# A two-layer decoder on one core: attentions with one more pipeline stage, the window mask on VectorE, and loops written out

## What was changed

All three `heads_attention` stages get one more period: the normalisation of a sequence and its turn move to a period of their own, and several operations move within a period. In l0a the second of the two mask products goes; GpSimd sets the hidden weights to zero after the exponential (`affine_select`). In l1a both mask products go: VectorE adds the mask while it takes the negative maximum, for each head's 128 columns by itself (`tensor_tensor_reduce`), and sets hidden weights to zero after the exponential by a minimum with a table of 0 and 2 (`zero_hidden`). In l1x the rotated queries and keys are scaled ahead of the last of the four maxima, and the input's turn uses another PSUM bank. The product with the values waits for the zeroed weights in l0a and l1a. `pipeline` has no loop any more: in every stage that uses it, all periods are written out. The experts' weights are split into high and low halves in two parts, after l0a and after l0x, where both were done after l0a.

```diff
 def pipeline(eng, body, depth, turn=2, count=B):
 
-
-
-    last = count + depth - 1
-    head = 1 + turn if turn > 2 else 2 * turn
-    steady = (count - head) // turn * turn
-    for t in range(head):
-        body(t, t % turn, lambda s, t=t: 0 <= t - s < count)
-    with eng.Fori(head, head + steady - turn + 1, turn) as t:
-        for i in range(turn):
-            body(t + i, (head + i) % turn, lambda s: True)
-    for t in range(head + steady, last):
+    for t in range(count + depth - 1):
         body(t, t % turn, lambda s, t=t: 0 <= t - s < count)
...
-    SC, PV = 3, 4
+    XN, PR, QK, SC, PV = 1, 2, 3, 4, 5
...
-        xn_tp = turn_bank[:, 0:D]
+        xn_tp = (vm_bank if late else turn_bank)[:, 0:D]
...
-                        if mask is None and j == 3:
+                        if (mask is None or mask_by_dve) and j == 3:
                             last.then_inc(scores_done, 1)
-                if mask is not None:
+                if mask is not None and not mask_by_dve:
                     for g in range(HG):
                         pe.matmul(score_banks[g][:], k.ident_bf[:],
                                   mask[:, None, :].broadcast_to([P, 4, S]), start=False, stop=True,
                                   skip_group_check=True).then_inc(scores_done, 1)
 
             def scores_turned(b, par):
-                for g in range(HG):
-                    pe.wait_ge(max_done, 4 * b + g + 1)
-                    if mask is not None:
-                        pe.matmul(score_banks[g][:], mask[:],
-                                  k.ident_bf[:, None, :].broadcast_to([P, 4, S]), start=True, stop=True,
-                                  skip_group_check=True)
+                pe.wait_ge(max_done, 4 * b + 4)
                 for j in range(4):
                     for g in range(HG):
                         c, _, half = head_rows(group_heads(g)[j])
                         strip = slice(32 * g, 32 * g + 32)
                         pe.matmul(score_banks[g][:, j * S:(j + 1) * S],
                                   k_t[strip, par, half, c, :], q_t[strip, par, c, :],
-                                  start=mask is None and j == 0, stop=True, skip_group_check=True)
+                                  start=j == 0, stop=True, skip_group_check=True)
...
-                pe.wait_ge(exp_done, 4 * b + 4)
+                pe.wait_ge(exp_done if mask is None else zeroed, 4 * b + 4)
...
             def body(t, phase, live):
-                par, other, sc = phase % 2, (phase - 1) % 2, (phase - SC) % 2
                 if live(SC):
-                    scores(t - SC, sc)
+                    scores(t - SC, (phase - SC) % 2)
                 if live(PV):
-                    weighted_values(t - PV, phase % 4)
-                if live(1):
-                    project_qk(t - 1, other)
+                    weighted_values(t - PV, (phase - PV) % 4)
+                if live(XN):
+                    turn_x(t - XN, (phase - XN) % 2)
+                if live(PR):
+                    project_qk(t - PR, (phase - PR) % 2)
                 if live(PV):
                     turn_o(t - PV)
-                if live(2) and late:
-                    turn_qk(t - 2)
+                if live(QK) and late:
+                    turn_qk(t - QK)
                 if live(SC):
                     turn_max(t - SC)
-                    scores_turned(t - SC, sc)
+                    scores_turned(t - SC, (phase - SC) % 2)
                     add_max(t - SC)
-                if live(0):
-                    turn_x(t, par)
                 if live(PV):
                     turn_o_n(t - PV)
-                if live(1):
-                    project_v(t - 1, other)
+                if live(PR):
+                    project_v(t - PR, (phase - PR) % 2)
                 if live(PV):
                     project_out(t - PV)
-                if live(1) and rotated and not late:
-                    turn_qk(t - 1)
+                if live(PR) and rotated and not late:
+                    turn_qk(t - PR)
             pipeline(pe, body, PV + 1, 4)
...
+            def head_max(b, g):
+                dve.wait_ge(scores_done, 4 * b + g + 1)
+                waits(dve, parts_done, b)
+                if mask_by_dve:
+                    for j in range(4):
+                        last = dve.tensor_tensor_reduce(
+                            masked[:, g, j, :], score_banks[g][:, j * S:(j + 1) * S], mask,
+                            -1.0, -2 * NEG, ALU.add, ALU.min, neg_max[:, g, j:j + 1])
+                    last.then_inc(max_done, 1)
+                else:
+                    dve.tensor_reduce(neg_max[:, g, :],
+                                      score_banks[g][:].rearrange("p (j s) -> p j s", j=4),
+                                      axis=AX.X, op=ALU.max, negate=True).then_inc(max_done, 1)
+
+            def max_parts(b):
+                dve.wait_ge(max_done, 4 * b + 4)
+                waits(dve, max_p_done, b)
+                dve.tensor_copy(neg_max_parts[:, :, 0:4], neg_max[:]).then_inc(high_done, 1)
+                dve.wait_ge(high_done, b + 1)
+                dve.tensor_tensor(neg_max_parts[:, :, 4:8], neg_max[:],
+                                  neg_max_parts[:, :, 0:4].bitcast(F32), ALU.subtract
+                                  ).then_inc(parts_done, 1)
+
+            def zero_hidden(b, g):
+                dve.wait_ge(exp_done, 4 * b + g + 1)
+                dve.tensor_tensor(probs_t[:, g, :, :], probs_t[:, g, :, :],
+                                  keep[:, None, :].broadcast_to([P, 4, S]), ALU.min
+                                  ).then_inc(zeroed, 1)
+
             def body(t, phase, live):
-                par, other = phase % 2, (phase - 1) % 2
+                par, xp = phase % 2, (phase - XN) % 2
                 if isinstance(t, int) and t == 0:
                     dve.memset(neg_max_parts[:].bitcast(F32), 0.0)
                     dve.memset(v[:], 0.0).then_inc(v_ready, 1)
                     dve.wait_ge(v_ready, 1)
                     dve.memset(v[:, :, :, HD:HD + 1], 1.0).then_inc(v_ready, 1)
+                if live(XN):
+                    b = t - XN
+                    dve.wait_ge(norm.rstd_done, b + 1)
+                    waits(dve, xn_tp_done, b - 1)
+                    dve.tensor_scalar(xn[:, xp, :], seq(x, b), norm.mean_var[:, xp, 0:1],
+                                      norm.rstd[:, xp, :], ALU.subtract, ALU.mult
+                                      ).then_inc(xn_done, 1)
                 if live(0):
                     if isinstance(t, int) and t in x_arrives:
                         dve.wait_ge(x_arrives[t], 16)
+                    waits(dve, xn_done, t - 1)
                     norm_statistics(dve, norm, k, x, t, par)
                 if live(SC):
-                    b = t - SC
-                    waits(dve, parts_done, b)
-                    for g in range(HG):
-                        dve.wait_ge(scores_done, 4 * b + g + 1)
-                        dve.tensor_reduce(neg_max[:, g, :],
-                                          score_banks[g][:].rearrange("p (j s) -> p j s", j=4),
-                                          axis=AX.X, op=ALU.max, negate=True).then_inc(max_done, 1)
-                    dve.wait_ge(max_done, 4 * b + 4)
-                    waits(dve, max_p_done, b)
-                    dve.tensor_copy(neg_max_parts[:, :, 0:4], neg_max[:]).then_inc(high_done, 1)
-                    dve.wait_ge(high_done, b + 1)
-                    dve.tensor_tensor(neg_max_parts[:, :, 4:8], neg_max[:],
-                                      neg_max_parts[:, :, 0:4].bitcast(F32), ALU.subtract
-                                      ).then_inc(parts_done, 1)
-                if live(2) and late:
-                    b = t - 2
+                    for g in range(HG - 1):
+                        head_max(t - SC, g)
+                if live(QK) and late:
...
+                if live(SC):
+                    head_max(t - SC, HG - 1)
+                    max_parts(t - SC)
...
+                if live(SC) and keep is not None:
+                    zero_hidden(t - SC, 0)
+                    zero_hidden(t - SC, 1)
...
+                if live(SC) and keep is not None:
+                    zero_hidden(t - SC, 2)
+                    zero_hidden(t - SC, 3)
...
+                if live(SC) and by_position:
+                    b = t - SC
+                    for g in range(HG):
+                        pool.wait_ge(exp_done, 4 * b + g + 1)
+                        pool.tensor_tensor(arrived[:, g:g + 1], k.eps[:, 0:1], k.eps[:, 0:1], ALU.add)
+                        pool.affine_select(probs_t[:, g, :, :], probs_t[:, g, :, :], [[0, 4], [1, S]],
+                                           ALU.is_ge, 0.0, base=0, channel_multiplier=-1
+                                           ).then_inc(zeroed, 1)
...
-                            pool_after=split_experts)
```

(124 more changed lines are left out.)

117 lines of the change are left out of this document (50 added, 67 removed).

## What the kernel has to compute

```python
def reference(x, ctx_1024, fside_BxS2_0, ...):       # x: 32 sequences x 128 x 256, float32
    x = x + _L0_attn_ref(_layernorm(x), ...)          # "l0a": causal, 16 heads of 16, rotary positions
    x = x + _L0_xattn_ref(_layernorm(x), ctx, ...)    # "l0x": one head over a context
    x = x + _L0_ffn_ref(_layernorm(x), ...)           # "l0f": the best of 8 experts
    x = x + _L1_attn_ref(_layernorm(x), ...)          # "l1a": causal, window of 64, 16 heads
    x = x + _L1_xattn_ref(_layernorm(x), ctx, pos..)  # "l1x": 16 heads over the context, rms norm, rotary
    x = x + _L1_ffn_ref(_layernorm(x), ...)           # "l1f": quantised gated layer
    return x

# in _L1_attn_ref
    allowed = (j <= i) & (j > i - WINDOW)             # WINDOW = 64
    scores = jnp.einsum('bhsd,bhtd->bhst', q, k) * SCALE + jnp.where(allowed, 0.0, -jnp.inf)
    weights = jax.nn.softmax(scores, axis=-1)
    out = jnp.einsum('bhst,bhtd->bhsd', weights, v)
# in _L0_attn_ref
    dots = jnp.where(i[:, None] < i[None, :], -100000.0, dots)
    attn = jax.nn.softmax(dots, axis=-1)
```

## The kernel as it stood

| | |
|---|---|
| device time, median of 3 runs (lowest to highest) | 1712.68 us (1711.1 to 1719.55) |
| the profiled execution: its time, its span | 1714.25 us, 1711.5 us |
| TensorE matmuls (PE) busy | 1464.5 us, 86% |
| VectorE (DVE) busy | 1127.2 us, 66% |
| ScalarE (ACT) busy | 674.2 us, 39% |
| GpSimd (POOL) busy | 534.1 us, 31% |

### Its profile

The page is one execution under the profiler, slowest core; times in us unless marked ns, Lnnn a source line. Parts: engine busy times, 40 slices in busy tenths (PEclk is TensorE's granted clock), DMA queues, the critical chain, the costliest instruction groups (busy, mean ns, idle before and its releaser), DMA issues. The chain is left out here.

```text
span 1711.5 us, 45661 instructions
## 1 busy us (share of the span) xinstructions
PE 1464.5 (86%) x16654; PEld 1100.0 (64%) x16654; DVE 1127.2 (66%) x2829; ACT 674.2 (39%) x1590; POOL 534.1 (31%) x652
## 2 busy tenths in 40 slices
PE   2899999997998999997999999985999999822866
PEld 1677777765996777775777777754777777611323
DVE  4777777763776888885444444434776777757987
ACT  0344444432332111111444444432555555533844
POOL 2333323350111111110000000006888888714007
PEclk9999999998999999998999999997999999975987
DMA  7000000000110000000000000000000000010002
GB/s 261 2 2 0 0 0 0 0 2 16 34 31 19 1 0 0 0 0 1 2 1 0 0 0 0 2 2 16 15 12 12 15 12 13 8 51 0 1 7 92
DMA packets 31919, 26.98 MB, mean 16 GB/s; under 512 B 3033, under 2 KB 30177, under 8 KB 31585
## 3 DMA queue, kind: packets, MB, share of 16 engines
q1 hardware_dynamic: 30528, 25.64, 4.6%
q10 hardware_dynamic: 1312, 0.29, 0.1%
HBM read 21.73 MB, written 4.19 MB: 15 GB/s over the span
## 5 line engine op out<-in xcount | busy, mean ns | idle before, releaser
L605 POOL TENSOR_TENSOR l1x_rms<-l1x_sum_sq,minus_half 128x32 f32<-128x32 f32 x32 | 185.1, 5785 | 2.5
L928 DVE SCALAR_TENSOR_TENSOR x_all<-l0f_pair,l0f_weight,x_all 128x256 f32 (+1 forms) x256 | 123.2, 481 | 34.1 <-PE l0f_pair L894 27.0
L501 DVE TENSOR_TENSOR x_all<-l1a_o_bank,x_all 128x256 f32 (+1 forms) x32 | 13.6, 425 | 138.4 <-PE l1a_o_bank L368 138.4
L122 POOL TENSOR_TENSOR l1a_var_eps<-l1a_mean_var,eps 128x1 f32<-128x1 f32 x32 | 6.1, 191 | 315.1 <-DVE l1a_mean_var L116 315.1
L509 ACT ACTIVATE l1a_probs_t<-l1a_scores 128x512 f32<-128x512 f32 x128 | 73.7, 616 | 65.6 <-PE l1a_scores L334 65.6
L509 ACT ACTIVATE l0a_probs_t<-l0a_scores 128x512 f32<-128x512 f32 x128 | 73.7, 617 | 65.1 <-PE l0a_scores L334 65.1
L589 POOL TENSOR_TENSOR l0a_by_sin<-l0a_qk,tables 128x256 f32<-128x256 f32 x64 | 58.3, 930 | 128.0 <-DVE l0a_qk L441 128.0
L417 DVE TENSOR_REDUCE l0a_neg_max<-l0a_scores 128x4 f32<-128x512 f32 x128 | 79.4, 682 | 28.1 <-PE l0a_scores L303 28.1
L417 DVE TENSOR_REDUCE l1a_neg_max<-l1a_scores 128x4 f32<-128x512 f32 x128 | 79.4, 683 | 25.1 <-PE l1a_scores L303 24.8
L894 PE MATMUL l0f_pair<-experts_high,l0f_xn_high 128*128 128x512 f32 x256 | 89.7, 431 | 0.0
L417 DVE TENSOR_REDUCE l1x_neg_max<-l1x_scores 128x4 f32<-128x512 f32 x128 | 79.5, 683 | 8.6 <-PE l1x_scores L296 8.1
(11 more groups left out here) (330 smaller groups left out, 4008.8 us busy)
## 6 DMA issues: line engine op xcount, KB each, us to landing
l0x_c_t<-in_ctx_t SPq DMA_DIRECT2D x32, 128.0 KB, 2.1
l1x_c_t<-in_ctx_t SPq DMA_DIRECT2D x32, 128.0 KB, 2.1
out<-x_all SPq DMA_DIRECT2D x8, 512.0 KB, 2.9
x_all<-in_x SPq DMA_DIRECT2D x1, 3584.0 KB, 13.1
L_experts_sb<-in_L_experts SPq DMA_DIRECT2D x1, 2048.0 KB, 12.1
L_attn_w_in_sb<-in_L_attn_w_in SPq DMA_DIRECT2D x2, 768.0 KB, 9.3
L_xattn_w_in_sb<-in_L_xattn_w_in SPq DMA_DIRECT2D x2, 768.0 KB, 14.6
l1f_down_raw<-in_w_down SPq DMA_DIRECT2D x1, 704.0 KB, 6.8
```

The source lines that it names most:

```text
L122: pool.tensor_tensor(n.var_eps[:, par, :], n.mean_var[:, par, 1:2], k.eps[:, 0:1], ALU.add).then_inc(n.eps_added, 1)
L501: dve.tensor_tensor(seq(x, b), out_p, seq(x, b), ALU.add).then_inc(x_done, 1)
L605: pool.tensor_tensor(rms[:], sum_sq[:], k.minus_half[:, 0:2 * H], ALU.pow).then_inc(rms_done, 1)
L928: dve.scalar_tensor_tensor(seq(x, b), pair_banks[e // 2][:, e % 2 * D:(e % 2 + 1) * D], weight[:, par, e:e + 1], seq(x, b), ALU.mult, ALU. ...
```

## Timing with the edit

Run time went down by 3.6%.

The changed kernel takes 1653.99 us (median of 4 runs, 1650.56 to 1655.01), the kernel before 1714.2 us beside it: a ratio of 0.964 (95% interval 0.961 to 0.967), 60 us less. The profiled execution took 1650.56 us with a span of 1648.5 us, 63 us less than the 1711.5 us before.

The account below looks back on a forecast made before the run. The prediction took TensorE to bound both masked attentions, and neither GpSimd nor TensorE to be full in the third. It summed 1713 - 28 - 4 - 20 + 6 - 6 to about 1661 us, between 1620 and 1705 us.

Parts of the forecast that it names:

- First attention, forecast 28 us less: First attention: one of two mask products, 33.7 us in all, leaves TensorE and GpSimd zeroes instead; 28 us gained.
- GpSimd's zeroing keeps pace: First attention: GpSimd zeroes 512 hidden weights in about 0.55 us, which keeps pace with the exponentials.
- the new order costs a little: First attention: the earlier normalisation puts a turn ahead of the maxima, so 28 us are counted of the product's 33.7.
- Second attention, forecast 4 us less: Second attention: both mask products, about 67 us, leave TensorE, but nearly all turns into a wait; 4 us gained.
- a ring of dependent steps: Second attention: scores, maxima, shift, exponentials, zeroing and next scores depend in turn, so TensorE's saving nearly all becomes a wait.
- VectorE's own load: Second attention: VectorE's work per sequence goes from 4.7 to 9.4 us, against TensorE's 8.3 us.
- the strongest way to a slower kernel: Second attention: sixteen masked maxima take 0.45 us each, not 0.29, adding 80 us; about 1740 us; chance of slower 0.09.
- Third attention, forecast 20 us less: Third attention: scaling rotated queries and keys before the last maximum starts GpSimd's next chain earlier; about 20 us gained.
- The forecast's limits: Third attention: up to 50 us are there by GpSimd's 266 of 325 us; TensorE's 284 us leave about 20.
- Written-out loops, forecast 6 us less: Pipelined stages: writing out the loops saves perhaps 6 us.
- Deeper pipelines, forecast 6 us more: All three attentions: deeper pipelines cost about 6 us in three more fills.

## Review

### Why the prediction was right, and which of its terms were not

The forecast was 1661 us (1620 to 1705) and the time is 1654 us, down 60 us from 1714. The direction and the total held. The main cause of the outcome is the first attention, 47.2 of 63 us of span, in two parts of like size: its second mask product went from TensorE (23.4 us), and the new order let TensorE wait less (23.8 us), above all for one copy on ScalarE. Two terms of the sum were off by more than 15 us and cancelled, so that the total came within 7 us is in good part luck.

- **First attention, forecast 28 us less, measured 47.2.** That one mask product leaves a TensorE-bound stage and that GpSimd's zeroing keeps pace was right: `affine_select`, GpSimd's zeroing, takes 0.633 us for 512 columns (0.55 forecast), about as long as an exponential. With the product put back in the zeroing's place the stage took 358.0 us in place of 334.6, so that exchange is worth 23.4 us of the 33.7 us that the product was busy. The step that failed was that the new order costs a little, since a turn moves ahead of the maxima. It earns 23.8 us (381.8 to 358.0 us with both mask products in place; by the spacing of the sequences, 10.87 to 10.27 us, about 19). ScalarE copies the turned output after the first exponential and not after the second, and TensorE's wait for that copy falls from 14.2 to 1.6 us. Putting only that copy back into the changed kernel cost 11.9 us in this stage. The wait stood in the trace before and was not read.
- **Second attention, forecast 4 us less, measured 12.8.** The forecast that nearly all of TensorE's saved products turns into a wait, in a ring of dependent steps (scores, maxima, shift, exponentials, zeroing, next scores), was right. With both mask products back on TensorE the stage took 362.5 us in place of 357.6, and the spacing of the sequences was 10.63 us in place of 10.40: moving the mask earned 5 to 7 us of 66 us of products. The rest is the order's, which the forecast put at nothing here; with ScalarE's output copy alone put back the stage took 372.2 us, no less than the 370.4 us before, so the moved mask gains only together with the new place of that copy. The ring is shown by leaving out the minima that set hidden weights to zero: the period fell from 10.40 to 9.37 us, just what the maxima then start earlier. VectorE's own load was over-counted: sixteen masked maxima follow each other every 0.211 us (0.29 forecast as a bound; the strongest way to a slower kernel had 0.45). In ten periods, 850 to 954 us, VectorE is busy 81.87 us, which is 8.2 us of a period in place of 9.4, and TensorE 87.26 us; neither is full. That a sequence of dependent steps and not VectorE's sum sets the period is what the forecast had; but it never added the ring's steps up, and its 4 us were a judgement. The Trainium skill, "Vector Engine (DVE) Microarchitecture Reference", section "Measured stream behaviour on trn2", states for built-in operations with one or two sources about 1.04 ns per column and about 75 ns per instruction once the queue overlaps; an estimate by it is 208 ns for 128 columns, and the 211 ns of this trace agree, though the trace lists the masked maximum as a custom operation (`CUSTOM_DVE_ANT_0`).
- **Third attention, forecast 20 us less, measured 4.5.** The step that failed was that scaling the rotated queries and keys before the last maximum starts GpSimd's chain earlier and so shortens the period. GpSimd's products waited for ScalarE's copy of the projections (45.4 us in all before, 21.6 after), not for the scaling. The new place tied the last maximum, and through it the exponentials, to GpSimd's power of 5.6 us (an operation for the rms norm): in every second sequence VectorE waits 0.63 us for the power, and the two small operations behind the last maximum then fall beside GpSimd's products and take 1.35 us in place of 0.35. With the four maxima ahead of the scaling again and all else as changed, the stage took 336.9 us in place of 351.8 and the kernel 1633.36 us. So the other moves in this stage earn 19.4 us, which the forecast put at nothing, and this one gives 15 us back. The forecast's limits do not come out of its rows either: 325 us less GpSimd's 266 leave 59, where it had 50, and less TensorE's 284 leave 41, where it had 20.
- **Written-out loops, forecast 6 us less, measured 6 us more.** With the loops written out and nothing else changed the kernel before took 1718.61 us (ratio 1.003, 1.002 to 1.005), all in the third attention, where VectorE's product with the cosines lost a race to GpSimd: 1.20 us at the median in place of 0.69. In the changed kernel this product takes 0.69 us at the median, so what written-out loops cost or save there is not shown.
- **Deeper pipelines, forecast 6 us more, measured about nothing.** From the first statistics to the first scores it is 20.6 us before and 20.6 after in the first attention, 13.7 and 14.0 in the second, 21.1 and 20.3 in the third; from the last scores to the next stage it is 20.9 and 19.8, 23.1 and 23.8, 18.0 and 17.5 us.

Not settled: of the order's 23.8 us in the first attention, the output copy's place gave 11.9 us when it alone was put back with GpSimd's zeroing in use; the rest was not taken apart. The place may be worth more where the mask product still stands (the order gave 0.60 us per sequence there, the copy 0.42 us without the product). How the 15 us in the third attention divide between the wait for the power and the slow operations beside GpSimd is open. That the race in the third attention alone makes written-out loops slower was read from the trace and not tried by itself.

### What to carry to other kernels

In a software pipeline over in-order engines, look in the list of waits for the bounding engine's small waits that come back in every period: 14.2 us stood there for one copy, and its place in another engine's order was worth half of what the removed product was worth. Before moving work off the bounding engine, walk the ring from the last exponential to the next: only what lands in that ring is paid for (1.03 us per sequence of the four minima's 2.7 us), and leaving out only that piece of work shows its price. An operation placed early "to start the next engine sooner" also delays all that stands behind it on its own engine.

### What the runs showed of the hardware that was not expected

- VectorE and GpSimd hold each other up on operands in SBUF. In the third attention a product of 128x512 on VectorE took 1.20 us when a GpSimd product began 0.07 us before it, and 0.69 us when both began at 1260.91 us in the kernel before; there GpSimd's two products took 1.95 us in all, in place of 1.40 at 1221.49 us in the changed kernel. Two operations of 128x16, a copy and a subtraction, took 0.71 and 0.64 us beside GpSimd's products and 0.17 to 0.18 us otherwise. The Trainium skill, "Trainium Architecture — The Big Picture", section "What this means for kernel authors", says that on the engines' side only the port pair of VectorE and GpSimd contends, and as an exclusive lock rather than a split of bandwidth; the trace agrees, since in the changed kernel the two slow operations end, at 1222.24 and 1222.92, just behind GpSimd's two products of 0.72 us each (1222.21 and 1222.89).
- A masked maximum appears as two VectorE instructions, 286 ns and a read of the accumulator of 83 ns, which overlap with the next maximum: the pace is 211 ns for 128 columns.
- GpSimd sets hidden weights of 128x512 to zero in 0.633 us, close to VectorE's 0.688 us for the minimum that does the same work in the second attention.

The rows of 1260.91 us:

```profile
1260.91 0.69 DVE L447 TENSOR_TENSOR l1x_by_cos<-l1x_qk,l_rope 128x512 f32<-128x512 f32 x1 [0.21 <-ACT l1x_qk L537]
1260.91 1.95 POOL L589 TENSOR_TENSOR l1x_by_sin<-l1x_qk,l_rope 128x256 f32<-128x256 f32 x2 [2.13 <-ACT l1x_qk L537]
```
